# Local attention's tiles loaded inside the phase before it, and row maxima carried by DMA through memory in global attention

## The chip, the core and the metric

One core of a Trainium2 chip runs the whole program. The time is the device time of one execution, in microseconds (us), lower is better. The engines named below are TensorE (PE), VectorE (DVE), ScalarE (ACT), GpSimd (POOL) and SyncE (SP, which issues most of the DMAs).

## What is computed

Four layers on an image batch, each with its residual. Only layers 0, 2 and 3 are touched.

```python
# layer 0 (x: 2 images, 64x64, 256 channels) and layer 2 (another norm, 3x3): local attention
attn = softmax(einsum('bnijd,bijkd', q, k_nb))     # 8 heads of 32, window 7x7, clamped at the borders
out  = einsum('bnijk,bnijkd', attn, v_nb)
# layer 1: fft, per-frequency mixing, inverse fft
# layer 3: global attention over the 4096 tokens of an image, 4 heads of 64
q, k, v = split(group_norm(x) @ w_qkv)
atten = softmax(einsum('bihd,bjhd->bijh', q, k) * scale, axis=2)
res   = einsum('bijh,bjhd->bihd', atten, v)
```

## The kernel before

The program is a chain of phases, each with its own buffers and semaphores. A phase ends when all its stores have landed, and all engines meet in a barrier before the next one begins. Between phases data goes through device memory.

**Front phase** (`front_phase`, names `f_...`; it runs three times, for layers 0, 2 and 3). It works through 16 groups of 512 tokens: normalise, turn on PE, multiply by the weights, split into high and low float16 parts, and store q and k (`qk_local`) and v (`v_local`). SP is one queue in program order. In turn g it waits until group g is normalised, issues the load of x for group g+2 (L210), waits for v of group g and stores it (L221), and then stores four parts of q and k (L227). DVE normalises group g+1 (L396 to L406 in layer 0, L409 to L417 in layer 2) before it splits v of group g (L438 to L445); PE turns group g+1 and then multiplies out v of group g. Groups 0 to 7 are image 0.

**Local attention** (`local_attention_phase`, `l_...`; layers 0 and 2). 512 steps, one for a patch of 8x16 queries of one head. A step has scores and mask (L1004, L1008 on PE), maximum (DVE), bias (POOL), exponential (ACT), turn (L1014), high and low part, and the product with v (L1034). Its first q, k, mask and v windows are loaded at its start: q and k of the first two heads, the identity, the masks, and the 96 (layer 0) or 64 (layer 2) windows of v for the first four heads, the windows by one DMA each (L931).

**Global attention** (`global_attention_phase`, `ga_...`; layer 3). 64 blocks (8 heads of the two images by 8 blocks of 512 queries), each of 16 steps `kp`. In a step PE computes scores for step kp+3 (two banks `ga_st`), two halves of a unit of maxima (`ga_mx`, two banks, L615), and then 24 products of the probabilities with v. ACT reads each `ga_st` twice, for `p32` and `p_hi` (L710, L713). The low parts `p_lo = p32 - p_hi` are shared out: POOL computes half 0 of each step (and half 1 where kp % 4 is 3, L599), DVE half 1 of the other steps (L760). They take turns. POOL's `low(j, kp)` first waits for DVE's low part of step kp-1, and DVE's for POOL's of the same step:

```python
# POOL                                            # DVE
pool.wait_ge(low_dve, ... lows(kp - 1) ...)       dve.wait_ge(low_pool, ... p ...)
```

In step kp DVE does in this order: reduce half 0 of a unit (L741), `low(j, kp + 1)`, reduce half 1, and at `kp == COL_STEP` also `max_to_cols` (L745 to L747); at `COPY_STEP` it copies the turned row (L752). A block's queries need the negated maxima as two rows of `ga_q_hm` before their first scores. At the end of a block ACT copies the sums (`ga_o_sum`, L727) and DVE divides (L778, L781).

## Time and profile before

| what | value |
|---|---|
| median of 3 runs | 5363.19 us (5362.64 to 5372.07) |
| the profiled execution: its own time | 5376.24 us |
| its span in the trace | 5374.4 us |
| PE, DVE, ACT, POOL busy | 86%, 71%, 70%, 45% of the span |
| granted TensorE clock, mean | 0.925 of full speed |

The profile is of one execution, 13 us above the median of the timed runs. Times in the trace are microseconds from the start of the span. Its phases lie in this order: front of layer 0 up to about 236, local attention of layer 0 to 778, the rest of layer 0 and layer 1 to 1646, front of layer 2 to about 1936, local attention to 2377, the rest of layer 2, group statistics and front of layer 3 to about 3006, global attention to 5272, and the last projection.

### The profile page before, as it was taken

The numbers are of one execution on the slowest core, as the hardware profiler recorded it, in microseconds if no ns is written. First come the engines' busy times: TensorE is split into PE (matmuls) and PEld (weight loads), VectorE is DVE, ScalarE is ACT, GpSimd is POOL, SyncE is SP. The second block draws the span as 40 slices with busy tenths as digits, with TensorE's granted clock in tenths as the row PEclk, the third lists the DMA queues.
The fourth block names the chain that finished last, engine by engine and source line by source line (L and its number), as shares of the span: only waits on it lengthen the run. The fifth ranks groups of instructions, "written<-read, shape, count | busy, mean of one in ns | idle before, by whom it ended". The sixth has DMA issues, their size and how long they took to land. (4 is left out here: it accounts for less than half of the span.)

```text
span 5374.4 us, 137553 instructions
## 1 busy us (share of the span) xinstructions
PE 4638.2 (86%) x49113; PEld 3052.8 (57%) x49113; DVE 3835.8 (71%) x7312; ACT 3771.1 (70%) x5816; POOL 2433.4 (45%) x3042
## 2 busy tenths in 40 slices
PE   6679978996865669979957799999999999999997
PEld 3356656663532347766634366666666666656666
DVE  6579986663124549864436788888888888888883
ACT  5479974441215759877725499989989899989993
POOL 4323323330002323333317366666666666666664
PEclk9789989998777869989969799999999999999999
DMA  4456631116255346642237501010010101010105
GB/s 145 147 128 132 136 92 47 54 53 172 47 151 166 125 129 140 139 90 73 81 102 238 148 4 37 4 31 10 17 23 6 33 5 36 5 36 5 36 5 193
DMA packets 562329, 433.00 MB, mean 81 GB/s; under 512 B 226907, under 2 KB 542429, under 8 KB 550877
## 3 DMA queue, kind: packets, MB, share of 16 engines
q1 hardware_dynamic: 543549, 408.35, 29.5%
q10 hardware_dynamic: 18464, 20.40, 1.2%
q8 instruction: 203, 3.33, 0.3%
q14 instruction: 113, 0.93, 0.1%
HBM read 268.91 MB, written 159.74 MB: 80 GB/s over the span
## 5 line engine op out<-in xcount | busy, mean ns | idle before, releaser
L599 POOL TENSOR_TENSOR ga_p_lo<-ga_p,ga_p_hi 128x512 f16<-128x512 f32 x1281 | 1460.5, 1157 | 810.5 <-DVE ga_p_lo L760 756.5
L741 DVE TENSOR_REDUCE ga_part_max<-ga_mx 128x1 f32<-128x512 f32 x2096 | 1377.4, 685 | 177.1 <-PE ga_mx L615 166.0
L710 ACT ACTIVATE ga_p<-ga_st 128x1024 f32<-128x1024 f32 x1027 | 1051.9, 1024 | 251.7 <-PE ga_st L633 189.8
L713 ACT ACTIVATE ga_p_hi<-ga_st 128x1024 f16<-128x1024 f32 x1026 | 1044.7, 1018 | 1.3 <-issue 1.3
L615 PE MATMUL ga_mx<-ga_k_hh,ga_q_hl 128*128 128x512 f16 x2096 | 808.2, 386 | 70.7 <-DVE ga_part_max L741 43.5
L655 PE MATMUL ga_o_ps<-ga_v,ga_p_lo 128*128 128x65 f16 x8192 | 857.6, 192 | 8.8 <-issue 8.7
L653 PE MATMUL ga_o_ps<-ga_v,ga_p_hi 128*128 128x64 f16 x8192 | 862.2, 195 | 0.0
L651 PE MATMUL ga_o_ps<-ga_v,ga_p_hi 128*128 128x65 f16 x8192 | 860.2, 193 | 0.0
L651 PEld LDWEIGHTS ga_o_ps<-ga_v,ga_p_hi 128*128 128x128 f16 x8192 | 761.6, 96 | 105.1 <-issue 22.3
L653 PEld LDWEIGHTS ga_o_ps<-ga_v,ga_p_hi 128*128 128x128 f16 x8192 | 760.6, 97 | 54.3 <-issue 1.1
L631 PE MATMUL ga_st<-ga_q_hl,ga_k_hh 128*128 (+1 forms) x2054 | 780.8, 380 | 11.6 <-issue 10.2
L633 PE MATMUL ga_st<-ga_q_hm,ga_k_lc 128*128 (+1 forms) x2054 | 781.1, 380 | 4.1 <-issue 4.1
L655 PEld LDWEIGHTS ga_o_ps<-ga_v,ga_p_lo 128*128 128x128 f16 x8192 | 762.3, 99 | 0.0
L760 DVE TENSOR_TENSOR ga_p_lo<-ga_p,ga_p_hi 128x512 f16<-128x512 f32 x769 | 530.5, 690 | 82.1 <-POOL ga_p_lo L599 55.9
L1070 ACT ACTIVATE l_ph<-l_pt 110x384 f16<-110x384 f32 (+1 forms) x1024 | 449.5, 439 | 130.0 <-PE l_pt L1014 114.9
L1093 DVE TENSOR_TENSOR l_pl<-l_pt,l_ph 110x384 f16<-110x384 f32 (+1 forms) x1024 | 497.5, 486 | 57.9 <-ACT l_ph L1070 53.2
L1014 PE MATMUL l_pt<-l_ident,l_p 128*110 128x128 f32 (+3 forms) x2560 | 483.0, 288 | 27.3 <-DVE l_pl L1093 22.2
L615 PEld LDWEIGHTS ga_mx<-ga_k_hh,ga_q_hl 128*128 (+1 forms) x2096 | 203.1, 97 | 522.2 <-DVE ga_part_max L741 359.2
L1124 POOL TENSOR_SCALAR l_bias<-l_neg_max 128x1 f32<-128x1 f32 x1024 | 196.4, 192 | 669.7 <-DVE l_neg_max L1088 659.0
L1064 ACT ACTIVATE l_p<-l_sc,l_bias 128x308 f32<-128x308 f32 (+1 forms) x1024 | 476.3, 465 | 8.4 <-POOL l_bias L1124 8.2
L1088 DVE TENSOR_REDUCE l_neg_max<-l_sc 128x1 f32<-128x308 f32 (+1 forms) x1024 | 410.1, 401 | 67.4 <-PE l_sc L1008 67.3
L1034 PE MATMUL l_ov<-l_v,l_ph 110*128 110x65 f16 (+3 forms) x2560 | 341.6, 197 | 55.2 <-DMA l_v<-v_local 54.0
(236 smaller groups left out, 8668.8 us busy)
## 6 DMA issues: line engine op xcount, KB each, us to landing
qk_local<-f_qks SPq DMA_DIRECT2D x128, 256.0 KB, 2.8
l_q<-qk_local SPq DMA_DIRECT2D x120, 256.0 KB, 5.1
l_k<-qk_local SPq DMA_DIRECT2D x120, 256.0 KB, 8.0
v_local<-f_vs SPq DMA_DIRECT2D x32, 520.0 KB, 3.3
att_local<-l_o SPq DMA_DIRECT2D x64, 256.0 KB
t_a<-att_local SPq DMA_DIRECT2D x32, 512.0 KB
x<-t_y SPq DMA_DIRECT2D x128, 128.0 KB
f_x<-x SPq DMA_DIRECT2D x32, 512.0 KB, 4.0
```

Source lines behind the costliest of these rows:

```text
L599: pool.tensor_tensor(p_lo[kp % RING][:, h, :], p32[kp % RING][:, h, :], p_hi[kp % RING][:, h, :], ALU.subtract).then_inc(low_pool, 1)
L615: pe.matmul(mx[x][:, :], q_hl[u][:, bass.ds(q0 + tq * P, P)], k_hh[u][:, (2 * c + x) * 512:(2 * c + x + 1) * 512], start=True, stop=True). ...
L631: pe.matmul(st[kp % ST][:, h, :], k_hh[u][:, keys], q_hl[u][:, bass.ds(q0, GT)], start=True, stop=False)
L633: last = pe.matmul(st[kp % ST][:, h, :], k_lc[u][:, keys], q_hm[u][:, bass.ds(q0, GT)], start=False, stop=True)
L651: pe.matmul(o, hi, vt[u][:, kt, 0:hd + 1], start=(kt == 0 and tq == 0), stop=done, skip_group_check=True)
L653: pe.matmul(o[:, 0:hd], hi, vt[u][:, kt, hd + 1:vw], start=False, stop=done, skip_group_check=True)
L655: last = pe.matmul(o, lo, vt[u][:, kt, 0:hd + 1], start=False, stop=done, skip_group_check=True)
L710: act.activation(p32[kp % RING][:, :, :], st[kp % ST][:, :, :], ACT.Exp, scale=exp_scale)
L713: act.activation(p_hi[kp % RING][:, :, :], st[kp % ST][:, :, :], ACT.Exp, scale=exp_scale).then_inc(exp_done, 1)
L741: dve.tensor_reduce(part_max[:, k // KC, part:part + 1], mx[x][:, :], AX.X, ALU.max).then_inc(mx_read, 1)
L760: dve.tensor_tensor(p_lo[kp % RING][:, h, :], p32[kp % RING][:, h, :], p_hi[kp % RING][:, h, :], ALU.subtract).then_inc(low_dve, 1)
L1093: dve.tensor_tensor(p_lo[s % SB][0:ck, :], pt[s % 2][0:ck, 0:NC * P], p_hi[s % SB][0:ck, :], ALU.subtract).then_inc(lo_ready, 1)
```

## The change

It has three parts.

**Front and local attention (layers 0 and 2).** A class `LocalTiles` holds local attention's identity, masks, q and k tiles and its first v tile, allocated ahead of both phases. The front phase gets two lists. `given` (identity, masks) is loaded ahead of the first turn. `made` (16 loads of q and k for heads 0 and 1, then all windows of v for image 0 and the first four heads: 96 in layer 0, 64 in layer 2) is issued by SP after the stores of turns 8 to 14, a seventh of the list after each; before the first of them SP waits until all stores up to turn 8 have landed. The phase ends when they too have landed. Local attention no longer loads them nor waits for them.

**Window of the 3x3 layer.** Its 10 rows of keys are cut into 5 and 5 rather than 7 and 3.

**Global attention.** The turned row of maxima is no longer made by PE (`max_rows`, 4 matmuls) and copied by DVE (`rows_to_q`). DVE writes its columns into a 128x32 tile, transposes it in 32x32 blocks, and SP stores it to `row_max` in memory, waits, and loads two rows of `ga_q_hm` from there. The bank that this frees is a third one for `ga_mx`. Maxima run 12 units ahead rather than 8, so `max_to_cols` moves from step 7 to step 3, and 24 rather than 16 halves are computed ahead of the first block. SP's loop is written out by blocks: the row of block mj comes first, then the store and the next head's loads. The constant row of `ga_q_hm` is now set by two 64x4096 fills ahead of the first maxima.

```diff
-            with sp.Fori(0, GROUPS // 2 - 1) as i:
-                for u in range(2):
+
+            given, made = ahead if ahead else ([], [])
+            BEGIN, END = GROUPS // B, GROUPS - 1
+            for dst, src in given:
+                sp.dma_start(dst, src).then_inc(ahead_in, 16)
+            for g in range(GROUPS):
+                u, i = g % 2, g // 2
+                if g + 2 < GROUPS:
                     sp.wait_ge(x_used[u], i + 1)
-                    load(2 * i + 2 + u, u)
-                    store(2 * i + u, u)
-            for u in range(2):
-                store(GROUPS - 2 + u, u)
+                    load(g + 2, u)
+                store(g, u)
+                if made and g == BEGIN:
+                    for w_ in range(2):
+                        stored = (g + 2 - w_) // 2
+                        sp.wait_ge(qk_stored[w_], 16 * QK_UNITS * stored + FREE)
+                        sp.wait_ge(v_stored[w_], 16 * stored + FREE)
+                if BEGIN <= g < END:
+                    n = len(made)
+                    for dst, src in made[(g - BEGIN) * n // (END - BEGIN):(g - BEGIN + 1) * n // (END - BEGIN)]:
+                        sp.dma_start(dst, src).then_inc(ahead_in, 16)
+            if ahead:
+                sp.wait_ge(ahead_in, 16 * (len(given) + len(made)))
...
 
 
@@ -477,8 +496,9 @@
     assert UNITS == KP
     RING = 4
     AHEAD = 3
-    EARLY = 8
-    COL_STEP, ROW_STEP, COPY_STEP = 7, 8, 9
+    EARLY = 12
+    COL_STEP = KP - EARLY - 1
+    MX = 3
     LOW_START = 3
     ST = 2
     LEAD = 2
...
@@ -503,10 +523,21 @@
         return sum(len(by_dve(x)) for x in range(kp + 1)), sum(len(by_pool(x)) for x in range(kp + 1))
 
     D_LOWS, P_LOWS = lows(KP - 1)
+    ITEMS = 2 * UNITS
+    WHOLE = ITEMS // MX * MX
```

```diff
-        max_cols = ph.sb("max_cols", [P, QT, P], F16)
+        max_cols = ph.sb("max_cols", [P, 32], F16)
+        max_rows = ph.sb("max_rows", [P, 32], F16)
-        mx = [ph.ps(f"mx{x}", [P, 512]) for x in range(2)]
+        mx = [ph.ps(f"mx{x}", [P, 512]) for x in range(MX)]
-        row_ps = ph.ps("row_ps", [P, GT])
...
+            def rows(mj):
+
+                u, q0 = mj // QB % 2, mj % QB * GT
+                sp.wait_ge(cols_ready, mj + 1)
+                sp.dma_start(row_max[mj % 2], max_rows[:, :]).then_inc(cols_out, 16)
+                sp.wait_ge(cols_out, 16 * (mj + 1))
+                for r in range(2):
+                    dst = q_hm[u][hd + r:hd + r + 1, q0:q0 + GT].rearrange("o (t b p) -> o t b p", t=QT, p=32)
+                    src = row_max[mj % 2].rearrange("(b o t) p -> o t b p", b=P // 32, t=QT)[r:r + 1]
+                    sp.dma_start(dst, src).then_inc(rows_in, 16)
...
+            rows(0)
+            for done in range(HEADS * QB + 1):
+                if done < HEADS * QB:
+                    rows(done + 1)
+                if done == 0 or done % PER_STORE:
+                    continue
...
+                sp.wait_ge(block_out, done + FREE)
+                sp.dma_start(img[:, tiles, :], o_head[u][:, tiles, :]).then_inc(head_stored[u], 16)
+
+                if done % QB == 0 and n + 2 <= HEADS:
                     load(n + 2, u)
...
-                    pe.wait_ge(mx_read, 2 * (base + k) + x - 1)
-                pe.matmul(mx[x][:, :], q_hl[u][:, bass.ds(q0 + tq * P, P)],
+                i = 2 * k + x
+                if not (isinstance(base, int) and 2 * base + items_read(i) <= 0):
+                    pe.wait_ge(mx_read, 2 * base + items_read(i))
+                pe.matmul(mx[bank_of(i)][:, :], q_hl[u][:, bass.ds(q0 + tq * P, P)],
...
-            def max_rows(mj):
-                pe.wait_ge(cols_ready, mj + 1)
...
-                            pe.wait_ge(q_ready, j + 2)
+                            pe.wait_ge(rows_in, 32 * (j + 2))
...
-                steps.link(dve.tensor_scalar(max_cols[:, :, hd], neg_max[:, :], 1.0 / STAT, None, ALU.mult))
-                dve.scalar_tensor_tensor(max_cols[:, :, hd + 1], neg_max[:, :], 1.0 / STAT, max_cols[:, :, hd],
-                                         ALU.mult, ALU.subtract).then_inc(cols_ready, 1)
-
-            def rows_to_q(mj, u, q0):
-                dve.wait_ge(rows_ready, mj + 1)
-                dve.tensor_copy(q_hm[u][hd:P, bass.ds(q0, GT)], row_ps[hd:P, :]).then_inc(q_ready, 1)
+                if not (isinstance(mj, int) and mj == 0):
+                    dve.wait_ge(cols_out, 16 * mj)
+                steps.link(dve.tensor_scalar(max_cols[:, 0:QT], neg_max[:, :], 1.0 / STAT, None, ALU.mult))
+                steps.link(dve.scalar_tensor_tensor(max_cols[:, QT:2 * QT], neg_max[:, :], 1.0 / STAT, max_cols[:, 0:QT],
+                                                    ALU.mult, ALU.subtract))
+                dve.transpose(max_rows[:, :], max_cols[:, :]).then_inc(cols_ready, 1)
...
-            dve.memset(max_cols[:, :, hd + 2:hd + 3], shift).then_inc(consts, 1)
             for u in range(2):
+                dve.memset(q_hm[u][hd:P, :], shift).then_inc(consts, 1)
                 dve.memset(k_lc[u][hd:hd + 3, :], STAT).then_inc(consts, 1)
```

```diff
+    def head_loads(self, n):
+        S, hd, u = H * W, self.hd, n % 2
...
+        return ([(self.q4[u][hd * x:hd * (x + 1), :], self.qk[0, channels, x % 2, toks]) for x in range(4)]
+                + [(keys[hd * x:hd * (x + 1), :], self.qk[1, channels, x // 2, toks]) for x in range(4)])
+
+    def made(self):
+
+        return (self.head_loads(0) + self.head_loads(1)
+                + [self.window_load(self.vwin0, 0, 0, t, ch) for t in range(PATCHES) for ch in range(self.NC)])
```

The order of instructions shows it at two places. First SP's queue in the front phase of layer 0. Before, a turn of the loop, with `L210` the load of x, `L221` the store of v and `L227` the stores of q and k (an ISA row is a wait or a register instruction):

```order
L227 DMA qk_local<-f_qks 256x1x512
L210 ISA [waits f0_x_used1]
L210 DMA f_x<-in_x 128x4x256
L221 ISA [waits f0_v_split]
L221 DMA v_local<-f_vs 128x4x520
L224 ISA
L227 REGISTER_ALU [waits f0_qk_lo]
L227 DMA qk_local<-f_qks 256x1x512
```

After, turn 8, its part of the list (`L258`), and turn 9 (`L214` loads x, `L225` and `L231` store):

```order
L214 DMA f_x<-in_x 128x4x256 [waits f0_x_used0]
L225 DMA v_local<-f_vs 128x4x520 [waits f0_v_split]
L231 DMA qk_local<-f_qks 256x1x512 [waits f0_qk_lo] x4
L258 DMA l_q<-qk_local 32x4096 [waits f0_qk_stored1,f0_v_stored1,f0_v_stored0,f0_qk_stored0]
L258 DMA l_q<-qk_local 32x4096 x3
L258 DMA l_k<-qk_local 32x4096 x4
L258 DMA l_q<-qk_local 32x4096 x4
L258 DMA l_k<-qk_local 32x4096 x4
L214 DMA f_x<-in_x 128x4x256 [waits f0_x_used1]
L225 DMA v_local<-f_vs 128x4x520 [waits f0_v_split]
L231 DMA qk_local<-f_qks 256x1x512 [waits f0_qk_lo] x4
L258 DMA l_v<-v_local 110x1x260 x2
```

Between the stores of one turn and the x load at the head of the next there now stand 16 loads, and behind the first stores a wait for those stores.

Second, DVE in global attention, at the step in which the columns are made. Before, at step 7 (the bracketed semaphore names are of hardware semaphores named in the first phase, and used again here):

```order
L741 TENSOR_REDUCE ga_part_max<-ga_mx 128x1 [waits f0_var_ready]
L744 ISA
L745 TENSOR_REDUCE ga_neg_max<-ga_part_max 128x4 [waits f0_std_ready]
L101 ISA
L746 TENSOR_SCALAR ga_max_cols<-ga_neg_max 128x4 [waits f0_square_ready]
L101 REGISTER_ALU
L747 SCALAR_TENSOR_TENSOR ga_max_cols<-ga_neg_max,ga_max_cols 128x4 [waits f0_square_ready]
L739 ISA
L741 TENSOR_REDUCE ga_part_max<-ga_mx 128x1 [waits f0_var_ready]
L757 REGISTER_ALU
L759 REGISTER_ALU [waits f0_norm_steps]
L760 TENSOR_TENSOR ga_p_lo<-ga_p_1,ga_p_hi 128x512 [waits f0_marker]
```

After, at step 3:

```order
L780 TENSOR_REDUCE ga_neg_max<-ga_part_max 128x4 [waits f0_std_ready]
L101 ISA
L783 TENSOR_SCALAR ga_max_cols<-ga_neg_max 128x4 [waits f0_sum_ready,f0_square_ready]
L101 REGISTER_ALU
L784 SCALAR_TENSOR_TENSOR ga_max_cols<-ga_neg_max,ga_max_cols 128x4 [waits f0_square_ready]
L101 REGISTER_ALU
L786 STREAM_TRANSPOSE ga_max_rows<-ga_max_cols 128x32 [waits f0_square_ready]
L774 ISA
L776 TENSOR_REDUCE ga_part_max<-ga_mx 128x1 [waits f0_var_ready]
L791 REGISTER_ALU
L793 REGISTER_ALU [waits f0_norm_steps]
L794 TENSOR_TENSOR ga_p_lo<-ga_p_1,ga_p_hi 128x512 [waits f0_marker]
```

The place between two low parts (`ga_p_lo`) is the same; one instruction, the transpose, has come in ahead of the next reduce and the next low part, and each of the two column instructions is now waited for by the one behind it.

## Rows read from the trace of the kernel before

**Rows 1.** Stretches of time, L1008 alone (one matmul a step): length, PE, PEld, PEclk, DMA.
```profile
236.00:320.00 84.00, 13.45 (x34) 3.73 (x34) 0.64 0.51 121
320.00:420.00 100.00, 30.35 (x104) 9.94 (x104) 1.00 0.59 131
...
1939.00:2010.00 71.00, 14.16 (x44) 5.04 (x44) 0.59 0.56 130
1990.00:2000.00 10.00, 2.79 (x8) 0.90 (x8) 0.50 0.32 85
2010.00:2110.00 100.00, 32.32 (x135) 13.28 (x134) 1.00 0.69 145
```

**Rows 2.** SP's timeline, layer 0: start, us, what is issued, how often.
```profile
193.64 0.39 SPq L221 DMA_DIRECT2D v_local<-f_vs  x1
...
197.84 0.73 SPq L210 DMA_DIRECT2D f_x<-in_x  x1
207.21 0.40 SPq L221 DMA_DIRECT2D v_local<-f_vs  x1
...
251.57 24.70 SPq L931 DMA_DIRECT2D l_v<-v_local  x24
...
341.96 20.41 SPq L931 DMA_DIRECT2D l_v<-v_local  x24
```

**Rows 3.** The page's DMA issues: count, KB each, us from issue to landing.
```profile
qk_local<-f_qks SPq DMA_DIRECT2D x128, 256.0 KB, 2.8
...
f_x<-x SPq DMA_DIRECT2D x32, 512.0 KB, 4.0
```

**Rows 4.** Busy time by stretch while global attention's first heads load; last the GB/s.
```profile
3010.00:3040.00 30.00, 16.72 (x28) 2.82 (x28) 25.99 (x33) 0.00 (x0) 0.00 (x0) 0.50 1.09 215
```

**Rows 5.** SP's timeline, layer 2's front.
```profile
1894.57 0.40 SPq L210 DMA_DIRECT2D f_x<-x  x1
1907.09 0.40 SPq L221 DMA_DIRECT2D v_local<-f_vs  x1
```

**Rows 6.** ACT's timeline, copies of the sums (64 in all, the last shown last).
```profile
3957.59 0.39 ACT L727 ACTIVATE ga_o_sum<-ga_o_ps 128x260 f32<-128x260 f32 x1
...
3991.56 0.39 ACT L727 ACTIVATE ga_o_sum<-ga_o_ps 128x260 f32<-128x260 f32 x1
...
5266.99 0.39 ACT L727 ACTIVATE ga_o_sum<-ga_o_ps 128x260 f32<-128x260 f32 x1
```

**Rows 7.** POOL's timeline in one block; in brackets its idle time before.
```profile
3926.61 1.16 POOL L599 TENSOR_TENSOR ga_p_lo<-ga_p,ga_p_hi 128x512 f16<-128x512 f32 x1 [1.57 <-DVE ga_p_lo L760]
3928.57 3.39 POOL L599 TENSOR_TENSOR ga_p_lo<-ga_p,ga_p_hi 128x512 f16<-128x512 f32 x3 [0.80 <-DVE ga_p_lo L760]
...
3936.68 3.39 POOL L599 TENSOR_TENSOR ga_p_lo<-ga_p,ga_p_hi 128x512 f16<-128x512 f32 x3 [0.80 <-DVE ga_p_lo L760]
3940.88 1.16 POOL L599 TENSOR_TENSOR ga_p_lo<-ga_p,ga_p_hi 128x512 f16<-128x512 f32 x1 [0.80 <-DVE ga_p_lo L760]
3943.60 1.16 POOL L599 TENSOR_TENSOR ga_p_lo<-ga_p,ga_p_hi 128x512 f16<-128x512 f32 x1 [1.55 <-DVE ga_p_lo L760]
```

**Rows 8.** DVE's timeline where the columns are made, same block.
```profile
3941.66 0.42 DVE L746 TENSOR_SCALAR ga_max_cols<-ga_neg_max 128x4 f16<-128x4 f32 x1
```

**Rows 9.** Waits in the block from 3923.8 to 3957.7: us, times, longest.
```profile
ACT ga_p L710 <- PE ga_st L633: 1.7, 5, 0.6
```

**Rows 10.** DVE's timeline at the start of global attention.
```profile
3016.93 3.47 DVE L792 MEMSET ga_k_lc<- 3x4096 f16 x1 [0.80 <-issue]
...
3043.61 0.18 DVE L746 TENSOR_SCALAR ga_max_cols<-ga_neg_max 128x4 f16<-128x4 f32 x1
...
3050.66 10.45 DVE L741 TENSOR_REDUCE ga_part_max<-ga_mx 128x1 f32<-128x512 f32 x16 [5.26 <-PE ga_mx L615]
```

**Rows 11.** PE's timeline: first maxima and first scores of global attention.
```profile
3020.51 1.03 PE L615 MATMUL ga_mx<-ga_k_hh,ga_q_hl 128*128 128x512 f16 x2 [24.80 <-DVEq L794]
...
3045.45 0.61 PE L631 MATMUL ga_st<-ga_q_hl,ga_k_hh 128*128 128x512 f16 x1 [0.79 <-DVE ga_q_hm L752]
```

More of the change, by code:

```diff
@@ L144, in front_phase @@
         eps = ph.sb("eps", [P, 1])
-        ab = [ph.sb(f"ab{u}", [P, 2, C]) for u in range(2)]
+        if group_affine is not None:
+            ab = [ph.sb(f"ab{u}", [P, 2, C]) for u in range(2)]
         gcol = ph.sb("gamma", [P, CH])
@@ L458, in _, with global_attention_phase @@
                 split(i, u)
-def global_attention_phase(nc, name, qk, v, ident, out, heads, scale):
+def global_attention_phase(nc, name, qk, v, row_max, out, heads, scale):
     S = H * W
@@ L505, in global_attention_phase, with bank_of, items_read @@
     D_LOWS, P_LOWS = lows(KP - 1)
+    ITEMS = 2 * UNITS
+    WHOLE = ITEMS // MX * MX
+    def bank_of(i):
+        return i % MX if i < WHOLE else i - WHOLE
+    def items_read(i):
+        if i >= MX:
+            return i - MX + 1
+        last = max(x for x in range(ITEMS) if bank_of(x) == bank_of(i))
+        return last + 1 - ITEMS
     with Phase(nc, name) as ph:
-        idf = ph.sb("ident", [P, P])
-        id16 = ph.sb("ident16", [P, P], F16)
         q_hl = [ph.sb(f"q_hl{u}", [P, S], F16) for u in range(2)]
@@ L550, in global_attention_phase @@
         FIRST = 4
-        CONSTS = 5
+        CONSTS = 4
+        PER_STORE = QB // STORES
         @block.sync
@@ L821, in window @@
     wr, wc = PR + k - 1, PC + k - 1
-    rows = P // wc
-    return wr, wc, rows, -(-wr // rows)
+    chunks = -(-wr // (P // wc))
+    return wr, wc, -(-wr // chunks), chunks
 def patch_origin(t, k):
@@ L981, in _ @@
                 if n + 2 < B * heads:
-                    load_head(n + 2, u)
+                    for dst, src in held.head_loads(n + 2):
+                        sp.dma_start(dst, src).then_inc(head_loaded[u], 16)
                 load_part(n)
@@ L997, in scores @@
                 vc = 0 if c == 0 else 2 if c == W - PC else 1
[L998 to L1001 removed]
+                if t == 0 and pair > 0:
+                    pe.wait_ge(head_loaded[u], 128 * pair)
                 pe.wait_ge(exp_done, s + 1)
@@ L2418, in build @@
     x1 = scratch("x1", (T, C))
-    front_phase(nc, "f0", "layer", x0, ident, a["w_qkv0"], a["b_qk0"], a["b_v0"], a["g10"], a["be10"],
-                qk_l, v_l, NHL, True)
-    local_attention_phase(nc, "l0", qk_l, v_l, ident, a["masks7"], att_l, NHL, 7, HDL ** -0.5)
+    with ExitStack() as stack:
+        held = LocalTiles(nc, stack, "l0", qk_l, v_l, ident, a["masks7"], NHL, 7)
+        front_phase(nc, "f0", "layer", x0, ident, a["w_qkv0"], a["b_qk0"], a["b_v0"], a["g10"], a["be10"],
+                    qk_l, v_l, NHL, True, ahead=(held.given, held.made()))
+        local_attention_phase(nc, "l0", held, att_l, HDL ** -0.5)
     split_tail_phase(nc, "t0", "layer", att_l, x0, ident, a["w_proj0"], a["b_proj0"], x1, True,
@@ L2435, in build @@
     x3 = scratch("x3", (T, C))
-    front_phase(nc, "f2", "arsinh", x2, ident, a["w_qkv2"], a["b_qk2"], a["b_v2"], a["g12"], a["be12"],
-                qk_2, v_2, NHL, True)
-    local_attention_phase(nc, "l2", qk_2, v_2, ident, a["masks3"], att_2, NHL, 3, HDL ** -0.5)
+    with ExitStack() as stack:
+        held = LocalTiles(nc, stack, "l2", qk_2, v_2, ident, a["masks3"], NHL, 3)
+        front_phase(nc, "f2", "arsinh", x2, ident, a["w_qkv2"], a["b_qk2"], a["b_v2"], a["g12"], a["be12"],
+                    qk_2, v_2, NHL, True, ahead=(held.given, held.made()))
+        local_attention_phase(nc, "l2", held, att_2, HDL ** -0.5)
     tail_phase(nc, "t2", "arsinh", att_2, x2, ident, a["w_proj2"], a["b_proj2"], x3, True,
```

156 lines of the change are left out of this document (58 added, 98 removed).

## Prediction

> **What bounds the kernel now.** I read four places of the trace, one for each thing that the change touches.
>
> The first is the start of a local phase, by stretches. At its steady rate layer 0 does 104 steps in 100 us, but in its first 84 us only 34, which would take 34/1.04 = 33 us: 51 us go to loading the first tiles. Layer 2 does 44 steps in its first 71 us at a steady 135 in 100 us: 71 - 32.6 = 38 us [rows 1]. That is all that loading ahead can give.
>
> The second is the front phase as SP and DVE see it. In layer 0 a turn takes 13.57 us, from one store of v (193.64) to the next (207.21). The load of x stands 4.20 us behind the store of v, and DVE, which turns to group g+1 as soon as v is split, wants the next x from about the time of that store, 207.2 [rows 2]. A load of x lands 4.0 us after issue [rows 3], so at 201.84: 5.4 us to spare. In layer 2 it goes out at 1894.57 and the v split is done at 1907.09 [rows 5]: 12.5 - 4.0 = 8.5 us to spare. These fronts are bound by DVE and PE, and any delay of SP beyond the spare comes out as time.
>
> The third is a block of global attention, from one copy of the sums to the next: 33.97 us, and on average over 37 blocks (5266.99 - 3991.56)/37 = 34.47 [rows 6]. In POOL's timeline there is no idle time but DVE's low part: four steps take 3936.68 - 3928.57 = 8.11 us, the operations back to back, with gaps of 0.80. Four times that is 32.44; twice in a block the gap is longer, 1.57 at its head and 1.55 where the columns are made: 32.44 + 0.77 + 0.75 = 33.96 [rows 7]. That is the whole block. So the alternation of POOL and DVE bounds it, and whatever lengthens DVE's part between two low parts is paid in full. ACT's waits for scores, 1.7 us in the block [rows 9], and PE's short ones for `ga_mx` lie inside this cycle and don't set it.
>
> The fourth is the start of global attention: the first maxima begin when DVE's constants are done (3020.51) [rows 11], the two column instructions are done by about 3044.0, and the first scores start at 3045.45 [rows 10, 11]. Then 16 halves are reduced ahead, 10.45 us, before the second block's steps run [rows 10].
>
> **The change, front phases.** Chunk of turn 8 in layer 0: 16 loads of 256 KB are 4.19 MB. The head loads of global attention ran at 215 GB/s [rows 4], so 19.5 us, and the x load behind them is last. Before them SP waits for its own stores, 2.8 us [rows 3], and x's own 0.5 MB takes 2.4 us more: 24.7 us against the 4.0 + 5.4 that are free, so **+15**. The bound below takes the issue alone, at the 0.73 us of x's own load [rows 2]: 16 x 0.73 + 2.8 - 5.4 = +9.
>
> Turns 9 to 14: 16 windows each, at 20.41/24 = 0.85 us of SP a window [rows 2], W = 13.6 us. x for turn g+3 goes out W + 4.2 after v of turn g is stored, and lands 4.4 later with its wait; v of turn g is split one period after x for g+1 was there. So two turns take 13.57 + 8.6 + W = 35.8, one 17.9 instead of 13.57. Over some 5.5 turns: **+24**. With 1.03 a window (24.70 us for 24, when the phase loads its first) [rows 2] it would be 5.5 x (19.3 - 13.57) = +32, with the 0.73 of x's load +19. The last chunk ends before the store of the last turn, and that comes late by what SP is behind DVE there: **+8**. Layer 0's front: +47.
>
> Layer 2's front: 11 of the head loads in the first chunk, 2.9 MB or 13.4 us; 13.4 + 2.8 + 2.4 - 4.0 - 8.5 = +6. A turn takes (16.8 + 8.6 + 10)/2 = 17.7, not quite 1 us over its 16.8: +4. End: +5. **+15.**
>
> **Local phases.** What stays of the 51 us: barrier, first step, and PE's clock. While layer 2 loads, the clock is granted at 0.50 (the level of 1.2 GHz) with PE nearly idle, and it does 8 steps in 10 us at 1990 where 13.5 is the steady rate [rows 1]. After a front that ends with PE waiting, I expect the same level for about 30 us: 12 us lost; with 5 us for setup 17. The gain is 51 - 17 = **-34** in layer 0 and 38 - 17 = **-21** in layer 2 (to -46 and -33 if the clock is high from the start). The windows cut 5 and 5 have the same columns and bytes: nothing.
>
> **Start of global attention.** Two 64x4096 fills: a fill of 4096 two-byte columns takes 3.47 us on 3 partitions, and its neighbour starts 0.80 later [rows 10]; 2 x 4.27 less 0.3 for the fill that goes, **+8**, all ahead of the first maxima, which wait for the constants. The row by two transfers in a row, the second issued when the first has landed: a 256 KB store takes 2.8 us [rows 3]; two with their issue 6.6 instead of the 1.6 from columns to scores [rows 10, 11], **+5** (below: +2; above: +15, if they queue behind the second head's loads). 24 halves instead of 16: **+5** (10.45/2) [rows 10]. Sum **+18**.
>
> **Blocks.** PE's four turns and DVE's copy of the row go: neither was in POOL's cycle. The transpose comes in where the gap is 1.55, ahead of a low part, and so do two links that now wait. The nearest rows: on 128x4 a multiply takes 0.18 and 0.42 [rows 8, 10], a reduce of 128x512 0.69 [rows 10]. A 128x32 transpose belongs near the smallest: 0.15 with start and link 0.05; **0.2 us x 63 = +13** (0.1 to 0.45: +6 to +28). The multiply of 0.42 ran until 3942.08 while POOL's operation ran until 3940.88 + 1.16 = 3942.04, and at the start, with POOL idle, the same multiply took 0.18 [rows 7, 8, 10]: it was held until POOL let go. The Trainium skill (SBUF — State Buffer, "Who interferes with whom") says that a tensor_scalar may take the port pair that DVE shares with GpSimd, and then waits for the whole of the other's instruction; the trace agrees, 0.42 against 0.18, and the change does not free it. For the transpose the skill (VectorE: DVE Perf Modes, "The three transpose paths") gives 311 ns for 128x128 in bf16; by that, and the links, the sum would have +22 instead of +13.
>
> The row in steady state has time: made in step 3, stored and loaded within some 8 us, needed at the scores for the next block 10 steps or 20 us later. Behind a head's loads (4.2 MB, 19.5 us by the rate of [rows 4]) it would only just arrive; SP issues it ahead of them.
>
> **Sum.** 47 + 15 - 34 - 21 + 18 + 13 = **+38 us**. The profiled execution's own time was 5376.24, 13 us above the median of the runs; on the median's scale 5363 + 38, about **5400 us**.
>
> **Rivals.**
> *The fronts hide the loads.* If x's load does not come behind the chunk's bytes (its packets share the engines with them) and windows issue in SP's idle time, only the late last stores are paid, +8 and +5. Then 13 - 55 + 18 + 13 = -11: **5352**. For it: DMA is at 0.5 to 0.6 even in the busy local phase [rows 1]. Against: issue on SP alone exceeds the spare. Chance 0.15.
> *The third bank frees global attention.* If POOL's cycle is not the bound but follows PE and ACT, then ACT's waits of 1.7 us a block go, or at least some 1.2: 63 x 1.2 = -76, with the rest +25: **5312**. For it: PE waits for `ga_mx` all the time. Against: POOL has no gap left. It decides from the point where POOL's gap is filled by waiting for something else than DVE's low part. Chance 0.11.
> *Smaller prices, no change.* The bounds below together: fronts 9 + 19 + 4 and +8, transpose 0.1 or +6, start 8 + 2 + 5: 61 - 55 = **+6**, 5369; below zero with the clock high early. Chance 0.14.
> *The row comes late in every block.* If its three transfers took over 20 us, POOL's cycle would wait at each head of a block; 1 us late is +63: 5460. Nothing in the rows is that slow. Chance 0.03.
> Forecast 0.57.
>
> **Numbers.** Runs of this kernel tell some 0.2% (11 us) from nothing. Faster (under 5352): the third bank and half of the hidden loads, 0.11 + 0.08 with 0.01 from the small prices, 0.20. Same: the rest of these two and 0.02 of the forecast, 0.22. Slower: 0.58. Range 5330 to 5435: below it lies the third bank; above it, windows at 1.03, the row at +15 and a transpose at 0.45 together. The forecast's own range is 5378 to 5425.
>
> **What would show it.** In the fronts, stores of v of turns 9 to 14 some 17 to 18 us apart in layer 0, one gap of nearly 29 after turn 8, and the local phase starting 47 us later, with DVE idle for `f_x`. In the local phases, first steps within 5 us but at a granted clock of 0.50. In global attention, POOL's gaps still 0.80 and two long ones, the second about 1.75; PE waiting for low parts where it waited for `ga_mx`; blocks of 34.2. First scores 13 us later from the phase's start. Wrong would be it if x's loads land in time behind the chunks, or if blocks come out below 33.9.

## The result, and the profile after

| | before | changed | ratio, 95% interval |
|---|---|---|---|
| median of 5 runs | 5365.18 us (5362.64 to 5372.07) | 5336.12 us (5327.90 to 5337.92) | 0.994 (0.9925 to 0.9954) |
| profiled execution: own time, span | 5376.24, 5374.4 | 5332.48, 5330.5 | |

The change made the kernel faster, by 29 us on the medians. I had forecast 38 us slower, and the time lies at the lower edge of my range, on the other side of "no change". The two profiled executions are 44 us apart, so some 15 us of what their traces show belong to these executions and not to the kernels. Where the time went, from the first operation of DVE or ACT in a phase to the first of the next, in microseconds:

| stretch | before | changed | difference | forecast |
|---|---|---|---|---|
| front, layer 0 (to the first step) | 236.3 | 275.0 | +38.7 | +47 |
| local attention, layer 0 | 555.0 | 500.2 | -54.7 | -34 |
| rest of layer 0, layer 1 | 866.7 | 860.7 | -6.0 | 0 |
| front, layer 2 | 281.5 | 292.8 | +11.3 | +15 |
| local attention, layer 2 | 449.4 | 394.1 | -55.3 | -21 |
| up to global attention | 618.5 | 623.4 | +5.0 | 0 |
| global attention, to the first sums | 87.4 | 99.7 | +12.3 | +18 |
| first to last sums (63 blocks) | 2172.3 | 2176.3 | +4.0 | +13 |

So every loss that I forecast came, each somewhat smaller, and the gain in the two local phases was twice what I had given them. These are two single executions; what the other traces of the same code make of each row stands at the end of the experiments.

**Start of the local phases.** First the stretches of the changed kernel, with its mask product L1036 alone, to be set against [rows 1] (columns as there); in the second fence the first 20 us in pieces of 4:

```profile
272.00:292.00 20.00, 6.25 (x18) 2.02 (x18) 0.78 0.23 62
292.00:692.00 400.00, 124.37 (x427) 40.81 (x427) 1.00 0.57 124
```
```profile
274.00:278.00 4.00, 1.83 (x4) 0.57 (x4) 0.50 0.09 22
278.00:282.00 4.00, 1.34 (x4) 0.49 (x4) 0.67 0.27 74
282.00:286.00 4.00, 1.33 (x5) 0.38 (x4) 1.00 0.29 78
```

The first 3 us of the first stretch lie before the phase's first step (275.0); in the 17 that are left the steady rate of 427/400 makes 18 steps, and 18 were done. TensorE starts at a granted clock of 0.50, its level of 1.2 GHz, and is at 1.00 (2.4 GHz) 8 us later, and in these 8 us it did 8 steps. So the low clock cost nothing that can be read, and where 34 steps had taken 84 us there is no hole at all. Layer 2's phase starts the same way: 27 steps in the 20 us from 1928, at a mean clock of 0.88, and 28 in the next 20.

**The front of layer 0.** SP's timeline from turn 9 to turn 12, to be set against [rows 2] (the stores of q and k are left out):

```profile
153.11 0.50 SPq L225 DMA_DIRECT2D v_local<-f_vs  x1
...
181.74 0.37 SPq L225 DMA_DIRECT2D v_local<-f_vs  x1
...
185.27 11.48 SPq L258 DMA_DIRECT2D l_v<-v_local  x16
...
197.31 0.50 SPq L225 DMA_DIRECT2D v_local<-f_vs  x1
...
216.69 0.37 SPq L225 DMA_DIRECT2D v_local<-f_vs  x1
```

The stores of v are no longer 13.6 us apart: 181.74 - 153.11 = 28.6 after the heads' piece, as forecast ("nearly 29"), then 15.6 and 19.4 in turn, 17.5 a turn. And DVE waits where I expected it, for x, longest behind the heads' piece:

```profile
168.06 1.41 DVE L415 BATCH_NORM_STATS2 f_stats<-f_x 128x6 f32<-128x256 f32 x4 [15.22 <-DMA f_x<-in_x]
```

By the stores of v in the two traces the heads' piece cost 14.4 us (forecast 15), the end 8.3 (forecast 8), and the turns between 14.0 (forecast 24). Only four turns were stretched, by 3.5 us each, where I had counted 5.5 turns at 4.3. Of the stretch, the windows' price explains the smaller part: 11.48/16 = 0.72 us each on SP here (0.92 in the first piece, 14.65 us for 16, issued while the heads' bytes were under way), where I had taken 0.85 from SP in the busy local phase.

**A block of global attention.** ACT's copies of the sums, against [rows 6]; POOL's timeline, against [rows 7]; DVE's where the columns are made, against [rows 8]; and two rows of the waits from 4010.56 to 4044.76, against [rows 9]:

```profile
4078.91 0.39 ACT L762 ACTIVATE ga_o_sum<-ga_o_ps 128x260 f32<-128x260 f32 x1
4113.12 0.39 ACT L762 ACTIVATE ga_o_sum<-ga_o_ps 128x260 f32<-128x260 f32 x1
```
```profile
4023.26 1.16 POOL L645 TENSOR_TENSOR ga_p_lo<-ga_p,ga_p_hi 128x512 f16<-128x512 f32 x1 [1.75 <-DVE ga_p_lo L794]
```
```profile
4019.58 0.69 DVE L794 TENSOR_TENSOR ga_p_lo<-ga_p,ga_p_hi 128x512 f16<-128x512 f32 x1 [1.02 <-POOL ga_p_lo L645]
...
4021.13 0.41 DVE L783 TENSOR_SCALAR ga_max_cols<-ga_neg_max 128x4 f16<-128x4 f32 x1
4021.57 0.16 DVE L784 SCALAR_TENSOR_TENSOR ga_max_cols<-ga_neg_max,ga_max_cols 128x4 f16<-128x4 f32 x1
4021.77 0.21 DVE L786 STREAM_TRANSPOSE ga_max_rows<-ga_max_cols 128x32 f16<-128x32 f16 x1
```
```profile
DVE ga_p_lo L794 <- POOL ga_p_lo L645: 3.7, 4, 1.0
...
PEld ga_o_ps L691 <- POOL ga_p_lo L645: 1.6, 4, 0.5
```

A block takes 4113.12 - 4078.91 = 34.21 us instead of 33.97: the transpose, 0.21 us and forecast at 0.2, stands in POOL's long gap, which went from 1.55 to 1.75 (forecast 1.75). The third bank freed nothing: PE's waits for `ga_mx` fell from some 6 to 1.8 us a block, and it waits for low parts instead (1.6). But DVE got something new, four pauses of about 1 us in a block (3.7 us together, 1.1 before), each ahead of the low part that follows POOL's three in a row. They will be of use below. At the changes of head the new global attention gained: the last sums come only 4.0 us later in relation to the first, where 63 blocks of about 0.22 would make 14. The changes of head differ from execution to execution, so the 10 us are of these two traces; averages over more come to the same (below).

**Start of global attention.** DVE's, PE's and SP's timelines, against [rows 10, 11]:

```profile
2951.29 3.47 DVE L823 MEMSET ga_q_hm<- 64x4096 f16 x1 [0.91 <-DVE ga_max_cols L819]
...
2968.28 19.23 DVE L776 TENSOR_REDUCE ga_part_max<-ga_mx 128x1 f32<-128x512 f32 x32 [0.70 <-PE ga_mx L662]
...
2988.17 0.21 DVE L786 STREAM_TRANSPOSE ga_max_rows<-ga_max_cols 128x32 f16<-128x32 f16 x1
```
```profile
2992.64 0.61 PE L671 MATMUL ga_st<-ga_q_hl,ga_k_hh 128*128 128x512 f16 x1 [6.26 <-DMA ga_q_hm<-row_max]
```
```profile
2988.47 0.34 SPq L603 DMA_DIRECT2D row_max<-ga_max_rows  x1
2989.89 1.39 SPq L608 DMA_DIRECT2D ga_q_hm<-row_max  x2
```

The fills cost what I took (3.47 each). The row is back 4.3 us after the transpose (2988.38 to 2992.64): the small store landed within 1.4 us, the two loads within 2.8, where I had taken 2.8 for each of the two. And 32 reductions take 19.23 us with three banks where two banks made them 22.19. That is the difference between +12 and +18.

### The profile page after: what moved, and what is told of

Its sections match the earlier page's. It is cut to its first block and busy times, and to the rows that moved or that the text cites. A ratio compares the mean times of both kernels' runs of the same rounds, so it can differ in the third digit from the quotient of the medians.

```text
span 5330.5 us, 137603 instructions
## 1 busy us (share of the span) xinstructions
PE 4566.6 (86%) x48861; PEld 2954.6 (55%) x48861; DVE 3774.8 (71%) x7321; ACT 3758.8 (71%) x5815; POOL 2430.2 (46%) x3042
## 5 line engine op out<-in xcount | busy, mean ns | idle before, releaser
L776 DVE TENSOR_REDUCE ga_part_max<-ga_mx 128x1 f32<-128x512 f32 x2104 | 1360.1, 683 | 62.6 <-PE ga_mx L662 57.1
L1042 PE MATMUL l_pt<-l_ident,l_p 128*110 128x128 f32 (+2 forms) x2560 | 466.1, 280 | 67.8 <-DVE l_pl L1114 46.3
L284 POOL TENSOR_TENSOR f_qks<-f_lin,f_qks 128x512 f16<-128x512 f32 x192 | 249.9, 1310 | 310.8 <-ACT f_qks L372 308.3
```

Source lines behind the costliest of these rows:

```text
L776: dve.tensor_reduce(part_max[:, k // KC, part:part + 1], mx[bank_of(2 * k + x)][:, :], AX.X, ALU.max).then_inc(mx_read, 1)
```

## The experiments

Eleven more kernels, and the kernel before once more. Ratios are of a kernel's time to that of the kernel before as measured beside it. A difference between two changed kernels is of their medians; where their intervals overlap, the text says so.

**The parts apart.** `locals_only` has the fronts and local phases of the change and the old `global_attention_phase`; `ga_only` the reverse.

> Front and local phases of the change with global attention of the kernel before. In the profile of the changed kernel the fronts cost 39 and 11 us, the local phases give back 55 and 55, global attention costs 16 to 17. If these add up: about 48 us under the kernel before by its profile, 35 to 48 by the runs (the profiled execution of before was 11 us above its median). If global attention had a share in the gain instead: within 15 us of the changed kernel's time or above it.

> Kernel before with the new global attention alone. By the reading that POOL's alternation with DVE bounds a block and the transpose adds 0.2 us to it: blocks of 34.2 and 34.4 us, start +12, together +12 to +18 us over the kernel before. If the third bank and the longer lead bring something at the changes of head (the 9 us that the profile shows there): toward +5 us. If the new global attention were what made the kernel faster: below it.

`locals_only`: 5312.06 us, 0.9891 (0.9875 to 0.9907), 55 us faster. `ga_only`: 5384.27 us, 1.0038 (1.0025 to 1.0051), 17 us slower. They add up to -37, with intervals of 7 to 9 us either way on each, against -29 measured for both. `locals_only` came out faster than the 35 to 48 us that I expected. The whole gain is in the fronts and local phases; global attention is a loss, as forecast.

**The cut of the 3x3 windows**, which I had booked at nothing:

```diff
     wr, wc = PR + k - 1, PC + k - 1
-    rows = P // wc
-    return wr, wc, rows, -(-wr // rows)
+    chunks = -(-wr // (P // wc))
+    return wr, wc, -(-wr // chunks), chunks
```

> Kernel before with the windows of the 3x3 layer cut 5 and 5 instead of 7 and 3, nothing else. My prediction's step: same columns and bytes, 0 us. Rival: the even cut is what raised layer 2's rate of steps from 27.5 to 28 in 20 us, then 6 to 15 us faster, all of it in local attention of layer 2.

5345.54 us, 0.9954 (0.994 to 0.9967): 21 us faster, with nothing else changed. My step was wrong and the rival right in sign, though the gain is larger than its 6 to 15 us. Its trace has local attention of layer 2 at 428.6 us, 11 to 13 less than the two traces of the same code without the long stall (`ga_only`, 439.3, and `before_again`, 442.0); the rest of the 21 lies in phases whose code is the same. The reason for the part in this phase is in PE's timeline. First a step of the kernel before, in layer 2's local attention, then one of `win55` (start, us, line, rows*columns of the stationary tile, then the moving one):

```profile
2150.96 0.18 PE L1036 MATMUL l_ov<-l_v,l_pl 126*128 126x33 f16 x1
2151.07 0.20 PE L1034 MATMUL l_ov<-l_v,l_ph 54*128 54x65 f16 x1
2151.11 0.18 PE L1036 MATMUL l_ov<-l_v,l_pl 54*128 54x33 f16 x1
2151.23 0.27 PE L1004 MATMUL l_sc<-l_k,l_q 128*128 128x180 f16 x1
```
```profile
2150.53 0.18 PE L1036 MATMUL l_ov<-l_v,l_pl 90*128 90x33 f16 x1
2150.56 0.19 PE L1034 MATMUL l_ov<-l_v,l_ph 90*128 90x65 f16 x1
2150.59 0.18 PE L1036 MATMUL l_ov<-l_v,l_pl 90*128 90x33 f16 x1
2150.62 0.26 PE L1004 MATMUL l_sc<-l_k,l_q 128*128 128x180 f16 x1
```

With 90 rows in both pieces the four starts are 0.03 us apart. With 126 and 54 it takes longer on the way into the tile of 54 rows (0.11) and out of it (0.12): 0.17 us a step more than at 0.03 each. It is in every step: from 2050 to 2220 both distances are 0.110 to 0.113 us in all of 229 steps. The loads of these stationary tiles take 0.09 to 0.10 us whether they have 54, 72, 90 or 126 rows. The waits show nothing of it: from 2100 to 2200 PE is busy for 100.00 of the 100 us and waits for nobody. In `win55`, in the same stretch, it is busy for 88.48 and does wait (us, times, longest):

```profile
PEld l_pt L1014 <- ACT l_p L1064: 26.1, 72, 0.5
...
PE l_pt L1014 <- DVE l_pl L1093: 6.6, 35, 0.3
```

To see whether it is the 54 rows or the unequal pieces, a cut of 6 and 4 rows (108 and 72 keys):

```diff
-    rows = P // wc
+    rows = P // wc if k == 7 else 6
```

> Kernel before with the windows of the 3x3 layer cut in 6 and 4 rows (108 and 72 keys) instead of 7 and 3 (126 and 54). 
5355.32 us, 0.9977 (0.9967 to 0.9988): 12 us faster, nearer to the 10 us of the rival, evenness, than to the 20 of the theory. But on the gaps, for which the two forecast opposite things, the trace is plain. `win64`, then the rates of four traces (L1008 alone: length, count, clock, in the order before, `before_again`, `win55`, `win64`):

```profile
2151.13 0.18 PE L1036 MATMUL l_ov<-l_v,l_pl 108*128 108x33 f16 x1
2151.16 0.19 PE L1034 MATMUL l_ov<-l_v,l_ph 72*128 72x65 f16 x1
2151.18 0.18 PE L1036 MATMUL l_ov<-l_v,l_pl 72*128 72x33 f16 x1
2151.21 0.26 PE L1004 MATMUL l_sc<-l_k,l_q 128*128 128x180 f16 x1
```
```profile
2026.00:2246.00 220.00, 71.08 (x296) 29.32 (x296) 1.00 0.67 142
```
```profile
2006.00:2246.00 240.00, 77.43 (x322) 31.91 (x322) 1.00 0.68 144
```
```profile
2006.00:2206.00 200.00, 67.29 (x280) 26.79 (x280) 1.00 0.71 150
```
```profile
2006.00:2206.00 200.00, 67.01 (x279) 26.68 (x279) 1.00 0.70 148
```

No gaps with 108 and 72, and a step takes 0.717 us, as with 90 and 90 (0.714), where before it took 0.743 and 0.745. That is 0.03 x 512 = 15 us of steady rate for either cut: the gaps are gone in both, and what a step gains is less than the 0.17 us since ACT and DVE come next (the waits above; ACT is busy for 97% of the time in `win55`). The Trainium skill (TensorEngine Tiling (Array Packing), "Key Properties") says that a change of the tiling mode, not just of the tile, drains TensorE. The Trainium skill (the same page, "Available Configurations") also has modes with tiles of 64 rows, half the height. That these kernels switch mode at 54 rows the traces cannot show; the gaps at 54 and none at 72, 90 and 108 agree with it. Why stays open, and so does where between 54 and 72 rows the gaps begin. The 5 and 5 cut is 9 us faster than 6 and 4 by the medians, with intervals that just touch; in the traces only 3 of these lie in this phase (428.6 and 431.3), and no cause is known for the others.

`before_again` is the kernel before, unchanged, for a second trace.

> The kernel before once more, for a second trace. Layer 2's local attention took 433 us in the first and 422 in a kernel with the same code there. If the stall of its first trace at 2256 (14 steps lost, clock 0.60) belongs to the code, it is here again; if it is of that one execution, the phase takes about 422 us.

Its local attention of layer 2 took 425.3 us from DVE's first operation to its last, against 433.0 in the first trace (442.0 and 449.5 in the measure of the table), with one short stall of some 5 steps at about 2250; the first trace had lost 14 there. So 8 us of the difference between the traces in this phase, and most of the 6 in layer 1, belong to the first execution.

**Loading ahead alone.** `locals73` is the first part of the change with the old cut and the old global attention.

```diff
-    chunks = -(-wr // (P // wc))
-    return wr, wc, -(-wr // chunks), chunks
+    rows = P // wc
+    return wr, wc, rows, -(-wr // rows)
```

> Kernel before with the tiles loaded ahead in the fronts, the old cut of 7 and 3 rows and the old global attention: the first part of the change alone. From the other runs, about 54 minus 21: 33 us faster than before (25 to 40). In layer 2's local attention the start is short, and the rate stays at the old 27.5 steps in 20 us, with gaps in the starts of the products with v. If the two parts help each other (loads hidden only if steps are even): outside that range.

5330.46 us, 0.9933 (0.9916 to 0.995): 35 us faster, as expected from the sums. So loading ahead brings 35 us, the cut some 18 to 21 by the medians, with it or without it, and global attention takes 17. In layer 2's local attention the traces have 414.2 us here and 393.4 in `locals_only`, 21 apart; 15 of these are the steady rate, and the trace of `locals73` has a longer stall.

**What the fronts pay.** `xfirst` takes the changed kernel and lets SP load x before it goes on with the list:

```diff
-                if g + 2 < GROUPS:
-                    sp.wait_ge(x_used[u], i + 1)
-                    load(g + 2, u)
+                if g == 0:
+                    sp.wait_ge(x_used[0], 1)
+                    load(2, 0)
                 store(g, u)
+                if g + 3 < GROUPS:
+                    sp.wait_ge(x_used[1 - u], (g + 1) // 2 + 1)
+                    load(g + 3, 1 - u)
```

> Changed kernel with one order changed in the fronts: SP issues the load of x for group g+3 right after the stores of turn g, ahead of that turn's piece of the list, instead of behind it. If x's late landing is what stretches the turns (the 39 and 11 us that the fronts cost): layer 0's front gets shorter by 10 to 20 us; what stays is SP's own issue, 4.4 + 11.7 = 16.1 us a turn against 13.57, 7 x 2.5 = 18 us and some for the last stores. If the loads' bytes themselves, or SP's issue alone, stretch them: within 5 us of the changed kernel.

5326.58 us, 0.992 (0.9905 to 0.9936), 10 us under the changed kernel. SP's timeline in layer 0's front (without the stores of q and k):

```profile
216.40 0.47 SPq L225 DMA_DIRECT2D v_local<-f_vs  x1
220.41 0.70 SPq L214 DMA_DIRECT2D f_x<-in_x  x1
221.17 11.48 SPq L261 DMA_DIRECT2D l_v<-v_local  x16
232.69 0.47 SPq L225 DMA_DIRECT2D v_local<-f_vs  x1
```

A turn takes 16.3 us now, SP issues without a pause, and the front is bound by that alone (4.0 for the stores, 0.7 for x, 11.5 for 16 windows). Both of my mechanisms for the fronts are seen: x behind the piece, worth about 1.2 us a turn over SP's own, and SP's issue, which is most of it. But the gain in layer 0's front fell short of the 10 to 20 us expected: from the store of v in turn 9 to the last one it is 6.5 us (106.9 against 113.4), and layer 2's front took 287.6 us instead of 292.8. That makes the 10 of the medians, whose intervals overlap.

**Global attention.** `two_banks` is the changed kernel with `MX = 2`.

> Changed kernel with two banks of maxima instead of three, all else the same. If the block is POOL's alternation with DVE: within 5 us of the changed kernel, blocks of 34.2 us, and PE waits for maxima again. If the third bank carries part of it (DVE's waits for maxima fell from 2.1 to 0.3 us a block): up to 63 x 0.5 = 30 us slower.

5346.21 us, 10 us over the changed kernel, the intervals (0.994 to 0.997 and 0.9925 to 0.9954) overlapping. Its steady blocks are 34.17 and 34.41 us, as with three banks. So a bank does nothing for the block. At the start it is worth 5 us (104.6 us to the first sums instead of 99.7; the first 32 reductions take 22.19 again), and perhaps some at the changes of head. `early13` puts the columns where DVE pauses:

```diff
-    EARLY = 12
+    EARLY = 13
```

> Changed kernel with EARLY 13, so that the columns are made in step 2, where DVE has about 1.0 us of waiting for POOL's three low parts in a row, instead of in step 3 between two low parts. If the alternation of POOL and DVE is the bound and the columns lengthen it: POOL's long gap of 1.75 us becomes 0.8, blocks of 33.25 us, 63 x 0.95 = 60 us faster than the changed kernel, about 5276. If PE or ACT (2.1 us of waits a block) bound it as well: 10 to 40 us faster. If maxima of a block are late because of the lead: no gain.

5318.17 us, 0.9908 (0.9893 to 0.9923): 18 us under the changed kernel, not 60. DVE's and POOL's timelines at the columns:

```profile
4001.71 0.32 DVE L783 TENSOR_SCALAR ga_max_cols<-ga_neg_max 128x4 f16<-128x4 f32 x1
4002.07 1.07 DVE L784 SCALAR_TENSOR_TENSOR ga_max_cols<-ga_neg_max,ga_max_cols 128x4 f16<-128x4 f32 x1
```
```profile
3999.74 3.38 POOL L645 TENSOR_TENSOR ga_p_lo<-ga_p,ga_p_hi 128x512 f16<-128x512 f32 x3 [0.80 <-DVE ga_p_lo L794]
4004.66 1.16 POOL L645 TENSOR_TENSOR ga_p_lo<-ga_p,ga_p_hi 128x512 f16<-128x512 f32 x1 [1.54 <-DVE ga_p_lo L794]
```

An operation on 4 columns took 1.07 us instead of 0.16. It ended at 4003.14, and POOL's third operation at 3999.74 + 3.38 = 4003.12: it was held for the whole of it, and with it the pause was gone, and POOL's gap was 1.54 again, where it had been 1.75: steady blocks of 34.00 and 34.22 us. The operation has two operands in SBUF. `negbank13` keeps `EARLY = 13` and puts the negated maxima into PSUM, in a bank that `MX = 2` leaves:

```diff
-    EARLY = 12
+    EARLY = 13
...
-    MX = 3
+    MX = 2
...
-        neg_max = ph.sb("neg_max", [P, QT])
...
+        neg_max = ph.ps("aux", [P, 512])[:, 0:QT]
```

> EARLY 13 as before, two banks of maxima, and the negated maxima in the bank that this frees, so that the second column instruction has one operand in SBUF and not two. With EARLY 13 that instruction took 1.07 us instead of 0.16, to the end of a POOL operation, so the columns did not fit into DVE's pause. If two SBUF operands against POOL's reads are the cause: it takes 0.2 us, POOL's second long gap goes to 0.8, blocks of 33.2 to 33.3 us, 63 x 0.75 = 45 us faster than EARLY 13 alone. If the hold comes from elsewhere (link, transpose): no gain, within 5 us of EARLY 13, or slower by what the missing bank costs.

5285.82 us, 0.9854 (0.9835 to 0.9873): 32 us under `early13`, 50 under the changed kernel. The same places of its trace:

```profile
3996.68 0.16 DVE L783 TENSOR_SCALAR ga_max_cols<-ga_aux 128x4 f16<-128x4 f32 x1
3996.87 0.16 DVE L784 SCALAR_TENSOR_TENSOR ga_max_cols<-ga_aux,ga_max_cols 128x4 f16<-128x4 f32 x1
```

Both run in 0.16 us beside POOL, and steady blocks are 33.22 and 33.48 us: 0.95 less than in the changed kernel, which is the whole of the columns' time in POOL's gap (1.75 to 0.80), although there are only two banks (whose price at the start, 4 to 5 us, is paid here). The Trainium skill (SBUF — State Buffer, "Who interferes with whom") has this too: a DVE instruction with two SBUF inputs contends with a GpSimd instruction that reads SBUF, and one with at most one such input, outside the modes that use two ports, does not. The traces agree, with 1.07 and 0.16 us.

`bank_div` moves the division as well, to step 7 of the next block, and its reciprocals into the same bank:

```diff
-        rden = ph.sb("rden", [P, QT])
...
+        neg_max, rden = aux[:, 0:QT], aux[:, QT:2 * QT]
...
                     reduce_half((j + n) * UNITS, k, 0)
+                    if kp == DIV_STEP:
+                        if before:
+                            divide(*before, steps)
...
+            def divide(a, j, u, qb, steps):
                 dve.wait_ge(sums_out, j + 1 + FREE)
                 steps.link(dve.reciprocal(rden[:, :], o_sum[:, :, hd]))
```

> The kernel negbank13 with the division moved as well: each block's reciprocal and division run in step 7 of the next block, in DVE's pause, and the reciprocals lie in the spare bank, so that the division has one operand in SBUF. If POOL's alternation with DVE stays the bound to the end: its last long gap (1.56) goes to 0.8, blocks of 32.45 us, 48 us faster than negbank13, about 5238. If ACT is next (16 x 2.03 of exponentials and 0.3 for the sums make 32.8 us of its own work, and it waited 0.8 a block): blocks of 32.9 to 33.1 us, 8 to 20 us faster. If the later division holds ACT's copy of the sums or the next head's loads: slower at the changes of head.

5289.60 us, 0.9859 (0.9837 to 0.988): no better than `negbank13`, the intervals overlapping. ACT's copies of the sums around a change of head, `bank_div` and then `negbank13`:

```profile
4134.41 0.39 ACT L763 ACTIVATE ga_o_sum<-ga_o_ps 128x260 f32<-128x260 f32 x1
4172.30 0.39 ACT L763 ACTIVATE ga_o_sum<-ga_o_ps 128x260 f32<-128x260 f32 x1
```
```profile
4128.82 0.39 ACT L762 ACTIVATE ga_o_sum<-ga_o_ps 128x260 f32<-128x260 f32 x1
4162.17 0.39 ACT L762 ACTIVATE ga_o_sum<-ga_o_ps 128x260 f32<-128x260 f32 x1
```

and one row of `bank_div`'s waits from 4134 to 4173:

```profile
DVE ga_part_max L777 <- issue: 4.5, 1, 4.5
```

Steady blocks are 32.94 and 33.15, 0.3 us less (with two banks DVE's pause at step 7 is mostly a wait for maxima, 0.69, so the division still lengthens a gap to 1.29). But twice the second block of a head takes 37.9 instead of 33.35 us, and at four other changes of head it is 34.7 instead of 33.1. In the first two the row of waits says what for: DVE stands 4.5 us at the head of a reduction for nothing that the profile shows. Both are places where the outer loop of my longer DVE program jumps back. Where that loop is left for the last two heads the block takes 33.26 us, with the next head's 4.2 MB on their way as at the others, so the transfers alone are not the cause. That DVE waits for its own instructions is likely, and no run here tests it. Together these take back what the steady blocks gain. `all_in` is `bank_div` with `xfirst`:

> bank_div and xfirst together. The two touch different phases, so the gains should add: 8 to 12 us under bank_div, well under both kernels of the case.

5277.77 us, 0.9841 (0.9822 to 0.986): 12 us under `bank_div` as expected, and the lowest median of all, 87 us under the kernel before; its interval overlaps those of `bank_div` and `negbank13`. `xfirst` on top of `negbank13`, without the moved division, was not run.

**The phases over all traces.** Most phases have the same code in several of the fourteen traces. Their means, measured as in the first table:

| stretch | code of before: mean (lowest to highest), traces | changed code | difference | forecast |
|---|---|---|---|---|
| front, layer 0 | 232.4 (227.8 to 236.3), 5 | 277.6 (271.0 to 281.1), 7 | +45 | +47 |
| local attention, layer 0 | 554.3 (553.0 to 555.9), 5 | 500.0 (498.9 to 501.0), 9 | -54 | -34 |
| rest of layer 0, layer 1 | 859.5 (856.2 to 866.7), 5 | 859.1 (854.7 to 863.6), 9 | 0 | 0 |
| front, layer 2 | 281.1 (280.4 to 281.9), 5 | 292.2 (291.7 to 293.3), 7 | +11 | +15 |
| local attention, layer 2 | 443.6 (439.3 to 449.5), 3 | 393.6 (393.0 to 394.3), 8 | -50 | -21 |
| up to global attention | 616.5 (615.3 to 618.4), 5 | 619.3 (614.4 to 623.4), 9 | +3 | 0 |
| global attention, to the first sums | 87.5 (87.0 to 87.7), 6 | 99.8 (99.6 to 100.1), 3 | +12 | +18 |
| first to last sums | 2174.8 (2172.3 to 2178.0), 6 | 2179.2 (2176.3 to 2181.7), 3 | +4 | +13 |

These differences add up to -29, which is what the medians have. The spread in layer 0's front is in turns without extra loads, which take 12.2 to 12.7 us in some executions and 13.5 to 14.2 in others; from turn 9 on the changed front is nearly the same in every trace (28.4 to 28.9 us for the gap behind the heads' piece).

## Why the prediction was wrong

- *"The windows cut 5 and 5 have the same columns and bytes: nothing."* This step failed. Bytes and columns are the same, the rows of the stationary tile are not: -21 us alone (`win55`), of which 15 are the steady rate (0.743 to 0.714 us a step). Before, PE's late starts around the tile of 54 rows stood in the trace; I had not read a step of that phase row by row, because no wait pointed there.
- *"12 us lost; with 5 us for setup 17", in each local phase.* This step failed too, and it is the larger part of the error. That the first tiles' loading is what the starts lose was right; what I took off for the clock was wrong. The clock does start at 0.50, for about 8 us, and there 8 steps were done instead of 8.5: together with the setup next to nothing is lost, not 17. The row at 1990 that I priced it by (8 steps in 10 us at 0.50) was one in which PE was also waiting for windows; low clock and few steps had the same cause there, and I took one for the cause of the other. In layer 0 the lost start was also larger than 51 us, since my steady rate of 104 in 100 us came from a stretch in which the phase was still catching up (320 in 300 us behind it). That makes -55 for -34 in layer 0. In layer 2, without the cut's 21 and the 8 of the first execution, it makes about -27 for -21. `locals73` measured the sum of loads ahead with their price in the fronts as -35, where my terms had +62 - 55 = +7.
- *The fronts, +47 and +15.* Right in mechanism (28.6 us after the heads' piece, DVE waiting for x). In the two profiled executions they were 12 us too dear together, over all traces 6 (+45 and +11): the windows' issue at 0.72 instead of 0.85 us, and four stretched turns instead of 5.5. The row for the price was from SP beside a busy local phase.
- *The blocks, +13.* POOL's alternation with DVE is the bound, the gap of 1.75 and blocks of 34.2 us came as worked out, `two_banks` left them there and `negbank13` took off just the gap. The forecast missed some 10 us that the changes of head gave back. That the third bank was no rival worth its 0.11 is shown by the same two.
- *The start of global attention, +18.* +12: two small transfers in a row take 4.3 us, not 6.6, and 32 reductions take 3 us less with a third bank (19.23 with three, 22.19 with two in `two_banks`), which I had given nothing here. `ga_only` measured global attention as +17 against my +31.

The sum, then, by the means over all traces: fronts 6 us too dear, global attention 14, the gain of the starts some 27 too small (20 in layer 0, the rest in layer 2), and the cut's 21 not seen; less 3 ahead of global attention, that is 65 of the 67 us between +38 and -29. The fronts are within the bounds that I gave. Global attention is not: +17 is under its lower bound of 21 (15 for the start, 6 for the blocks). The cut had no bound at all. The starts had one of -79, that I used only in passing ("below zero with the clock high early"). The time fell into my range by luck: its lower end was there for the third bank and for fronts that hide the loads, and neither came true.

## What to carry to other kernels

A phase whose first steps wait for loads is worth what it loses against its own steady rate, and the clock takes back little of it once the work is there; read that steady rate from a late stretch. Where contraction rows can be cut in several ways, look for gaps in PE's starts around a short piece, since no wait reports them: 54 rows had them, 72 did not, and between the two nothing was measured. In a cycle of two engines that hand work to each other, only the time between the hand-overs counts: move everything else into the pause beside it, and take DVE's small operands there from PSUM while GpSimd reads SBUF. Compare phases over several traces with the same code before giving a microsecond count to a cause.

## What the runs showed of the hardware that I had not expected

- A stationary tile of 54 rows between tiles of 126 and 128 costs 0.11 and 0.12 us to the next start, where starts of the same products are otherwise 0.03 us apart; 72, 90 and 108 rows cost nothing.
- A DVE operation on 4 columns with two SBUF operands is held for a whole operation of POOL, 1.07 us instead of 0.16; with one of them in PSUM it is not. A tensor_scalar with its one input in SBUF took 0.32 to 0.42 beside POOL, and 0.16 with it in PSUM.
- A transfer of 8 KB to device memory and two short rows back took 4.3 us in a row, the first 1.4 us from issue to the next issue.
- The issue of 16 window loads on SP took 11.5 us in a front, 14.65 while 4.2 MB of other loads were under way, and, at 20.41 us for 24, 13.6 in a local phase [rows 2].
- A granted clock of 0.50 at the start of a local phase cost nothing: 8 steps in its first 8 us, as at the steady rate, and 1.00 after that.
